# Attention probabilities turned by block transposes on VectorE and a round trip through DRAM, in place of TensorE transposes

## The edit

The four transposes of a unit on TensorE go. VectorE transposes the probabilities in 32x32 blocks into a new tile. SyncE then issues four DMA writes to DRAM, one for each band of 32 partitions, in pieces of 512 B, waits for them, and issues one 256 KB read, which brings the blocks to their places. ScalarE copies the high part from the read tile as before from PSUM, and GpSimd in place of VectorE takes the low part. The scores run three units ahead in place of two, in two PSUM banks, while the probabilities have one buffer in place of two. The order in which SyncE issues its loads, and the slots of the query products, of the last key projections and of the weight splits, are laid out anew.

```diff
-LATE_JOBS = {-2: (28, 29), -1: (30, 31)}
+LATE_JOBS = {-3: (28, 29), -2: (30, 31)}
...
-FIRST_SLOTS = [-8, -8, -7, -7, -6, -6, -5, -5, -4, -4, -3, -3, -2, -1]
-NEXT_ORDER = [("a", 1), ("a", 2), ("a", 6), ("b", 1), ("a", 7), ("b", 2), ("a", 4), ("b", 6),
-              ("a", 5), ("b", 7), ("b", 4), ("a", 3), ("b", 5), ("b", 3)]
+FIRST_SLOTS = [-8, -8, -7, -7, -6, -6, -5, -5, -4, -4, -4, -2, -1, -1]
+NEXT_ORDER = [("a", 1), ("a", 2), ("b", 1), ("b", 2), ("a", 6), ("b", 6), ("a", 7), ("b", 7),
+              ("a", 4), ("b", 4), ("a", 5), ("b", 5), ("a", 3), ("b", 3)]
 NEXT_SLOTS = [0, 0, 1, 1, 2, 2, 3, 3, 4, 4, 5, 5, 6, 7]
-LAST_ORDER = [("a", 1), ("a", 2), ("b", 1), ("b", 2), ("a", 6), ("b", 6), ("a", 7), ("b", 7),
-              ("a", 4), ("b", 4), ("a", 5), ("b", 5), ("a", 3), ("b", 3)]
-LAST_SLOTS = [0, 0, 1, 1, 2, 2, 3, 3, 4, 5, 6, 7, 8, 9]
+LAST_SLOTS = [0, 0, 1, 1, 2, 2, 3, 3, 4, 4, 5, 6, 7, 8]
...
-        prob = sb("prob", [P, 2, H, P])
+        prob = sb("prob", [P, H, P])
+        turned_32 = sb("turned_32", [P, H, H, BLK])
+        pt_raw = sb("pt_raw", [P, 2, H, H, BLK])
...
-        score_ps = ps("score_ps", [P, H * P])
-        pt_ps = ps("pt_ps", [P, H * P])
+
+        pt_kept = nc.dram_tensor("pt_kept", (2, P, H, P), F32, kind="Internal").ap()
+
+        score_ps = ps("score_ps", [P, 2, H * P])
...
+        def by_head(raw):
+
+            return raw.rearrange("p a h i -> p h a i")
+
+        def heads(pt):
+            return pt.rearrange("p (h a i) -> p h a i", h=H, a=H)
...
+            def swap_blocks(t):
+
+                kept = pt_kept[t % 2, :, :, :]
+                sp.wait_ge(turned, t + 1)
+                for a in range(H):
+                    rows = slice(a * BLK, (a + 1) * BLK)
+                    sp.dma_start(kept[:, a, :].rearrange("(c j) x -> j c x", c=H),
+                                 turned_32[rows, :, :, :].rearrange("j c h i -> j c (h i)")).then_inc(pt_out, 16)
+                if t >= 2:
+                    sp.wait_ge(ptlo_stored, t - 1)
+                sp.wait_ge(pt_out, 16 * H * (t + 1))
+                sp.dma_start(pt_raw[:, t % 2, :, :, :].rearrange("p a h i -> p a (h i)"),
+                             kept).then_inc(pt_in[t % 2], 16)
...
+                if unit(u + 3):
+                    swap_blocks(u + 3)
...
+            def pt_low(t):
+                pool.wait_ge(pthi_stored, t + 1)
+                minus(heads(pt_lo[:, :]), by_head(pt_raw[:, t % 2, :, :, :]), heads(pt_hi[:, :]).bitcast(F32)
+                      ).then_inc(ptlo_stored, 1)
...
             def exps(u):
                 par = u % 2
                 act.wait_ge(maxed, u + 1)
+                if u:
+                    act.wait_ge(turned, u)
                 for h in range(H):
-                    last = nc.scalar.activation(prob[:, par, h, :], score_ps[:, h * P:(h + 1) * P], ACT.Exp,
+                    last = nc.scalar.activation(prob[:, h, :], score_ps[:, par, h * P:(h + 1) * P], ACT.Exp,
                                                 bias=neg_max[:, par, h:h + 1],
                                                 accum_out=exp_sum[:, par, h:h + 1])
                 last.then_inc(exped, 1)
 
             def store_pt(t):
-                act.wait_ge(transposed, t + 1)
-                copy(pt_hi[:, :], pt_ps[:, :]).then_inc(pthi_stored, 1)
+                act.wait_ge(pt_in[t % 2], 16 * (t // 2 + 1))
+                if t:
+                    act.wait_ge(attended, t)
+                copy(heads(pt_hi[:, :]), by_head(pt_raw[:, t % 2, :, :, :])).then_inc(pthi_stored, 1)
...
-                minus(pt_lo[:, :], pt_ps[:, :], pt_hi[:, :].bitcast(F32)).then_inc(ptlo_stored, 1)
 
             def normalise(u):
                 par = u % 2
                 dve.wait_ge(exped, u + 1)
                 nc.vector.reciprocal(inv_sum[:, par, :], exp_sum[:, par, :]).then_inc(inverted, 1)
                 dve.wait_ge(inverted, u + 1)
-                nc.vector.tensor_tensor(prob[:, par, :, :], prob[:, par, :, :],
+                nc.vector.tensor_tensor(prob[:, :, :], prob[:, :, :],
                                         inv_sum[:, par, :].unsqueeze(2).to_broadcast([P, H, P]),
                                         ALU.mult).then_inc(normed, 1)
+
+            def turn_blocks(t):
+                dve.wait_ge(normed, t + 1)
+                if t:
+                    dve.wait_ge(pt_out, 16 * H * t)
+                nc.vector.transpose(turned_32[:, :, :, :].rearrange("p c h i -> p h c i"),
+                                    prob[:, :, :].rearrange("p h (c j) -> p h c j", c=H)).then_inc(turned, 1)
...
-                pe.wait_ge(exped, v) if v else pe.wait_ge(*job_freed(0))
+                pe.wait_ge(exped, v - 1) if v >= 2 else pe.wait_ge(*job_freed(v))
                 cols = slice((b % 4) * P, (b % 4 + 1) * P)
                 for h in range(H):
                     q = q_one[:, h, cols] if b < 4 else q_two[g % 2][:, h, cols]
-                    ins = nc.tensor.matmul(score_ps[:, h * P:(h + 1) * P], q, k_t[g % 2][:, b * P:(b + 1) * P],
+                    ins = nc.tensor.matmul(score_ps[:, v % 2, h * P:(h + 1) * P], q, k_t[g % 2][:, b * P:(b + 1) * P],
...
-            def turn_probs(t):
-                pe.wait_ge(normed, t + 1)
-                pe.wait_ge(ptlo_stored, t) if t else pe.wait_ge(*job_freed(1))
-                for h in range(H):
-                    ins = nc.tensor.transpose(pt_ps[:, h * P:(h + 1) * P], prob[:, t % 2, h, :], ident[:, :])
-                ins.then_inc(transposed, 1)
...
-                if unit(u + 2):
-                    scores(u + 2)
-                if unit(u + 1):
-                    turn_probs(u + 1)
+                if unit(u + 3):
+                    scores(u + 3)
```

More of the change, by code:

```diff
@@ L52 @@
                ("a", 4), ("b", 4), ("a", 5), ("b", 5), ("a", 3), ("b", 3)]
-FIRST_SLOTS = [-8, -8, -7, -7, -6, -6, -5, -5, -4, -4, -3, -3, -2, -1]
-NEXT_ORDER = [("a", 1), ("a", 2), ("a", 6), ("b", 1), ("a", 7), ("b", 2), ("a", 4), ("b", 6),
-              ("a", 5), ("b", 7), ("b", 4), ("a", 3), ("b", 5), ("b", 3)]
+FIRST_SLOTS = [-8, -8, -7, -7, -6, -6, -5, -5, -4, -4, -4, -2, -1, -1]
+NEXT_ORDER = [("a", 1), ("a", 2), ("b", 1), ("b", 2), ("a", 6), ("b", 6), ("a", 7), ("b", 7),
+              ("a", 4), ("b", 4), ("a", 5), ("b", 5), ("a", 3), ("b", 3)]
 NEXT_SLOTS = [0, 0, 1, 1, 2, 2, 3, 3, 4, 4, 5, 5, 6, 7]
-LAST_ORDER = [("a", 1), ("a", 2), ("b", 1), ("b", 2), ("a", 6), ("b", 6), ("a", 7), ("b", 7),
-              ("a", 4), ("b", 4), ("a", 5), ("b", 5), ("a", 3), ("b", 3)]
-LAST_SLOTS = [0, 0, 1, 1, 2, 2, 3, 3, 4, 5, 6, 7, 8, 9]
+LAST_SLOTS = [0, 0, 1, 1, 2, 2, 3, 3, 4, 4, 5, 6, 7, 8]
 NQ = len(FIRST_ORDER)
-ORDER = [FIRST_ORDER] + [NEXT_ORDER] * (G - 2) + [LAST_ORDER]
+ORDER = [FIRST_ORDER] + [NEXT_ORDER] * (G - 1)
 IN_SLOT = {}
@@ L67 @@
 RING = 7
+BLK = P // 4
 PAIR = {"a": 0, "b": 1}
@@ L89, in slot_products @@
     return IN_SLOT.get(u, [])
-def stored_late(g, i):
-    return g > 0 and ORDER[g][i] == ("a", 2)
 def build(nc, x, ctx_t, wq, wk, wv, wo, bq, bk, bv, bo, w_base, b_base, lora_a, lora_b,
@@ L219, in build @@
         qy_ps = ps("qy_ps", [P, 2, HALF])
-        job_ps = [score_ps[:, :], pt_ps[:, :], att_ps[:, :], out_ps[:, :]]
+        job_ps = [score_ps[:, 0, :], score_ps[:, 1, :], att_ps[:, :], out_ps[:, :]]
         small_in, ffn_in, bo_in, base_in = (sem(n) for n in ("small_in", "ffn_in", "bo_in", "base_in"))
@@ L256, in build @@
             "scored", "maxed", "exped", "inverted", "normed"))
-        transposed, pthi_stored, ptlo_stored = sem("transposed"), sem("pthi_stored"), sem("ptlo_stored")
+        turned, pthi_stored, ptlo_stored = sem("turned"), sem("pthi_stored"), sem("ptlo_stored")
+        pt_out, pt_in = sem("pt_out"), [sem(f"pt_in{i}") for i in range(2)]
         attended, othi_stored, otlo_stored = sem("attended"), sem("othi_stored"), sem("otlo_stored")
@@ L333, in load_o, with load_k @@
                 sp.dma_start(raw_o[:, h, :], wo[H * g + h, :, :]).then_inc(rawo_in[h], 16)
-            def load_kv(g):
+            def load_k(g):
                 for i in range(2):
-                    s = g // H
                     sp.wait_ge(k_spilled[i], 16 * (g + 1))
-                    sp.wait_ge(vhi_spilled[i], 16 * H * (s + 1))
-                    sp.wait_ge(vlo_spilled[i], 16 * H * (s + 1))
                 if g >= 2:
@@ L344, in load_kv, with load_vs @@
                 sp.dma_start(k_t[g % 2][:, :], k_kept[g, :, :]).then_inc(k_in[g % 2], 16)
+            def load_vs(g):
+                for i in range(2):
+                    s = g // H
+                    sp.wait_ge(vhi_spilled[i], 16 * H * (s + 1))
+                    sp.wait_ge(vlo_spilled[i], 16 * H * (s + 1))
                 if g >= 2:
@@ L395, in _ @@
                 sp.wait_ge(vlo_spilled[i], 16 * B)
-            load_kv(0)
-            for h in range(H):
[L398 to L409, removed]
-                    for h in range(H):
[L411 to L422, removed]
+            load_k(0)
```

(103 more changed lines are left out.)

## What the kernel has to compute

```python
q = (layernorm(x) @ Wq + bq).reshape(B, L, NKV, G, HDIM)   # B 8, L 128, NKV 8, G 4, HDIM 128
scores = einsum('blkgd,bmkd->bkglm', q, k) / sqrt(HDIM)
attn = softmax(scores, axis=-1)
o = einsum('bkglm,bmkd->blkgd', attn, v).reshape(B, L, NHEAD * HDIM)
x = x + (o @ Wo + bo)
x = x + ffn(layernorm(x))
```

## Baseline

| what | value |
|---|---|
| median of 3 runs | 624.45 us (622.35 to 625.74) |
| the profiled execution | 622.92 us, its span 620.8 us |
| TensorE busy over the span | 606.5 us, 98% |
| VectorE, ScalarE, GpSimd busy | 349.2 us (56%), 330.3 us (53%), 240.9 us (39%) |
| TensorE busy between 300 and 400 us | 99.91 us of 100 |
| share of the DMA engines between 300 and 400 us | 0.19, 59 GB/s |
| granted TensorE clock, mean | 0.994 |
| low part of the probabilities on VectorE (L807), x64 | 690 ns each |
| high part of the probabilities on ScalarE (L573), x64 | 599 ns each |
| a 128x512 low part on GpSimd (L441, wo_lo), x32 | 1301 ns each |

### Profiler output for the unedited kernel

The page is one execution under the profiler, slowest core; times in us unless marked ns, Lnnn a source line. Parts: engine busy times, 40 slices in busy tenths (PEclk is TensorE's granted clock), DMA queues, the critical chain, the costliest instruction groups (busy, mean ns, idle before and its releaser), DMA issues.

```text
span 620.8 us, 8951 instructions
## 1 busy us (share of the span) xinstructions
PE 606.5 (98%) x3078; PEld 506.1 (82%) x3078; DVE 349.2 (56%) x607; ACT 330.3 (53%) x971; POOL 240.9 (39%) x276
## 2 busy tenths in 40 slices
PE   7999989999999999999999999999999999989997
PEld 6888878778888888888888888888888888877886
DVE  3376721345565556555555665565556546658874
ACT  4345475455556556555655465555557553544522
POOL 1458988441514253233514241524244110342221
PEclk8999999999999999999999999999999999999999
DMA  8966565081113112300510331113113110200001
GB/s 285 339 194 181 173 192 181 34 302 38 35 69 102 35 35 89 115 1 34 143 63 1 102 103 35 34 69 102 35 35 101 36 54 0 69 2 23 28 35 51
DMA packets 40523, 55.15 MB, mean 89 GB/s; under 512 B 3600, under 2 KB 22032, under 8 KB 40480
## 3 DMA queue, kind: packets, MB, share of 16 engines
q1 hardware_dynamic: 40480, 54.60, 27.7%
HBM read 39.91 MB, written 14.68 MB: 88 GB/s over the span
## 4 chain that ended last, share of the span: by engine, by line
PE 81%; POOL 6%; DVE 5%; DMA 2%; ACT 2%; issue 2%; SPq 1%; ACTq 0%; DVEq 0%; POOLq 0%
PE out_ps L1142 28%; PE score_ps L1110 9%; PE qx_ps L1039 5%; PE qx_ps L1041 5%; PE qx_ps L1040 5%; PE pt_ps L1118 4%; PE qy_ps L1041 3%; PE qy_ps L1040 3%; PE qy_ps L1039 3%; PE att_ps L1039 3%; PE att_ps L1041 3%; POOL xn_lo L441 3%; PE att_ps L1040 3%; PE qy_ps L1214 2%; DVE xt_sum L807 2%
## 5 line engine op out<-in xcount | busy, mean ns | idle before, releaser
L573 ACT ACTIVATE pt_hi<-pt_ps 128x512 fp32r<-128x512 f32 x64 | 38.3, 599 | 148.6 <-PE pt_ps L1118 148.6
L441 POOL TENSOR_TENSOR wq_lo<-sum_q,wq_hi 128x256 fp32r<-128x256 f32 x64 | 46.9, 744 | 145.0 <-ACT wq_hi L573 145.0
L1142 PE MATMUL out_ps<-wo_hi,ot_hi 128*128 128x512 f32 x256 | 101.3, 396 | 1.0 <-POOL wo_lo L441 1.0
L1142 PE MATMUL out_ps<-wo_hi,ot_lo 128*128 128x512 f32 x256 | 100.2, 391 | 0.0
L1142 PE MATMUL out_ps<-wo_lo,ot_hi 128*128 128x512 f32 x256 | 99.6, 389 | 0.0
L662 ACT ACTIVATE prob<-score_ps,neg_max 128x128 f32<-128x128 f32 x256 | 90.7, 374 | 4.1 <-DVE neg_max L866 4.1
L891 DVE TENSOR_TENSOR y<-out_ps,y 128x512 f32<-128x512 f32 x64 | 44.2, 691 | 74.0 <-PE out_ps L1142 73.9
L441 POOL TENSOR_TENSOR wq_lo<-raw_q,wq_hi 128x256 fp32r<-128x256 f32 x48 | 35.5, 745 | 110.3 <-ACT wq_hi L573 110.3
L884 DVE SCALAR_TENSOR_TENSOR ot_lo<-att_ps,bias_v,ot_hi 128x512 fp32r<-128x512 f32 x64 | 48.0, 750 | 34.2 <-ACT ot_hi L673 33.5
L673 ACT ACTIVATE ot_hi<-att_ps,bias_v 128x512 fp32r<-128x512 f32 x64 | 44.3, 691 | 27.7 <-PE att_ps L1041 27.6
L1142 PEld LDWEIGHTS out_ps<-wo_hi,ot_hi 128*128 128x128 f32 x256 | 48.0, 188 | 11.9 <-POOL wo_lo L441 2.0
(11 more groups left out here) (198 smaller groups left out, 1290.4 us busy)
## 6 DMA issues: line engine op xcount, KB each, us to landing
raw_q<-in_wq SPq DMA_DIRECT2D x32, 256.0 KB, 3.3
raw_o<-in_wo SPq DMA_DIRECT2D x32, 256.0 KB, 3.3
vhi_kept<-vst_hi SPq DMA_DIRECT2D x16, 256.0 KB, 3.4
vlo_kept<-vst_lo SPq DMA_DIRECT2D x16, 256.0 KB, 3.0
k_kept<-kst SPq DMA_DIRECT2D x16, 256.0 KB, 2.5
ctx_raw<-in_ctx_t SPq DMA_DIRECT2D x8, 256.0 KB, 6.2
raw_v<-in_wv SPq DMA_DIRECT2D x8, 256.0 KB, 4.6
raw_k<-in_wk SPq DMA_DIRECT2D x8, 256.0 KB, 3.6
```

Source lines behind the costliest of these rows:

```text
L441: return nc.gpsimd.tensor_tensor(dst, a, b, ALU.subtract)
L1142: ins = nc.tensor.matmul(out_ps[:, :], s[:, par, cols], m[:, h, :], start=(h == 0 and i == 0), stop=(h == H - 1 and i == 2))
```

## Measured

The kernel now needs 0.79% less time.

The changed kernel takes 618.91 us (median of 20 runs, 616.34 to 621.36), the kernel before 623.43 us (20 runs). The ratio is 0.9921 with a 95% interval of 0.9907 to 0.9936: faster by 0.8%, about 5 us, and not by the 24 us that were forecast. The time lies 0.9 us above the stated range.

The account below looks back on a forecast made before the run. TensorE was taken to bound the kernel: 624.5 us less 64 x 0.44 = 28 us for the transposes gives about 596, plus 4 us for new waits makes 600 us, 8 in 10 between 592 and 618.

Parts of the forecast that it names:

- the stated range: Time of the whole changed kernel: 8 in 10 between 592 and 618 us, around the predicted 600 us.
- forecast of 28 us off TensorE: Four transposes a unit leave TensorE's chain: 64 x 0.44 = 28 us, nearly all on the path setting the end.
- the trip through DRAM: Between block transpose and high-part copy: issue of four writes, their landing and one read, put at 7 to 8 us.
- The exponentials: On the path from scores to attention product: four exponentials a unit, 4 x (0.37 + 0.21) = 2.4 us.
- a trip of 11 us: Strongest counter-case: small writes queue behind loads, round above 7.9 us a unit, about 645 us; slower by over 0.5%: 0.13.
- if nothing new waits: Condition on the whole kernel's time: 624.5 - 28 = about 596 us, before any allowance for new waits.
- 4 us allowed for all new waits: Allowance for one-product slots and slots where value and key loads share the queue; raises 596 to 600 us.
- one round of the loop: Two units share one probability-buffer round: 6.2 us a unit, against about 6.8 TensorE needs; fits, but barely.

## Review

### Why the forecast of 28 us off TensorE turned into 5

**Right: what the transposes cost and that it lay on the path.** The forecast took 0.44 us a unit for the four transposes on TensorE. In slots where nothing new waits, the step from unit to unit fell from 7.52 to 7.08 us. TensorE's busy time fell by 23 us. The direction, faster, was right.

**Right but priced too high: the trip through DRAM.** It was put at 7 to 8 us. In the regular slots four writes were issued in 1.8 us and landed 1.8 us after their issue, and the read 2.7 us after its own: in one such place the trip ran from the first write at 501.25 us to the issue of the read at 504.41 and its landing about 507.1, 5.9 us. With scores three units ahead that is hidden in the regular slots; neither SyncE's wait for the writes nor their bandwidth (a DMA share of 0.5 in the middle, 0.2 before) held up TensorE there. The Trainium skill, page "DMA: Bandwidth & Descriptors", section on the anatomy of one DMA, gives a fixed cost of about 2.0 us for a DMA on its GpSimd path, most of it completion. The 1.8 us of a 64 KB write issued by SyncE here is close to that. The exponentials were priced too high as well: the forecast added each activation and each read of its sum to 2.4 us, but they overlap, and the four take 1.5 us. One more sum does not come out: for a trip of 11 us the forecast named 645 us, but 0.6 us more in each of 64 units is 38 us, some 663 us. The trip took 5.9 us in the regular slots, so this had no part in the result.

**Wrong: "if nothing new waits", with 4 us allowed for all new waits.** The forecast compared busy sums and one round of the loop, and found every engine well below TensorE. It did not read the order of the work on the in-order engines and queues in the slots that differ from the rule. That is the step that failed. Of the 28 us, 5 were gained, so 23 were lost where 4 had been allowed. Three placements, put right together, give back 14 of the 19 us between forecast and result. Each was also put right alone (the single gains overlap, so they add up to 20 and not 14):

- **The base weights, about 8 us.** In the last group SyncE had to finish the trip of a unit's blocks through DRAM (four writes, the wait for them, one read) before it issued the loads of the base weights. ScalarE idled 9.2 us for them, with the next unit's probabilities, which had arrived, behind them in its list; TensorE idled 9.9 us. With the four loads put ahead of that trip and nothing else changed, the kernel took 610.89 us in place of 618.91. This one misplaced issue is the largest single hole.
- **The subtraction on GpSimd, about 8 us.** GpSimd's busy share of 52% was no danger, its order was: in two slots of each of six groups the low part of the probabilities stood behind four sums and two splits for the next group, and the slot took 7.68 us in place of 7.08. With the subtraction back on VectorE, transposes still off TensorE, the kernel took 610.95 us. All 12 slots took 7.08 us, 7.3 us less, but the slots with one product grew by 3.9 us together; another 5 us came off the last group, where the long stop of TensorE fell from 9.9 to 6.2 us and two units became 1 us shorter each.
- **Loads ahead of the writes at the start, up to 4 us.** Writes of 64 KB that land in 1.8 us elsewhere took up to 7.1 us behind 2.5 MB of loads in the same queue. With 1.5 MB of them, the keys and values of the second group, issued four slots later, the kernel took 614.45 us, 4.1 us less. Its trace shows 1.2 us of that at the start and 1.4 us near the end, far from these loads, so only a part is shown to be theirs.

With all three edits the kernel took 604.79 us, 19 us below the kernel before (ratio 0.9694), against the 24 us of the forecast. So the main cause of the small gain is shown: the transposes were taken off TensorE as counted, and 14 us of the gain went into waits that come from where loads and one subtraction stand in in-order lists. The length of the trip in the regular slots cost nothing.

**What is left is read from the traces and was not tried by itself.** Two parts remain in the kernel with all three edits. At the start it is 4.3 us behind the kernel before when unit 1 is added, though its profiled execution was some 2 us early: TensorE waits 2.0 us for the first probabilities and 4.4 us for the output weights, whose loads SyncE issues only behind the trip of unit 1, and runs at the lower clock behind that. And in the last group the steps of three units take 10.2 us in place of 9.45. The chain of waits of the changed kernel there is VectorE's own list:

```profile
565.47 0.10 DVE inv_sum L926
565.57 0.02 issue
565.59 1.83 DVE prob L928
567.43 0.02 issue
567.45 0.04 DVE turned L936
567.49 0.71 issue
568.19 0.75 DVE ot_lo L941
```

The timeline of VectorE in the kernel before, one round of the same work:

```profile
566.49 0.68 DVE L866 TENSOR_REDUCE neg_max<-score_ps 128x4 f32<-128x512 f32 x1
567.09 0.68 DVE L807 TENSOR_TENSOR pt_lo<-pt_ps,pt_hi 128x512 fp32r<-128x512 f32 x1
568.91 0.29 DVE L807 TENSOR_TENSOR za_stack<-qx_ps,za_stack 32x128 fp32r<-32x128 f32 x1 [1.14 <-ACT za_stack L573]
```

The subtraction that left VectorE had stood where VectorE waits for the exponentials anyway (1.14 us are left over behind it), so taking it away freed nothing. The block transpose that came stands behind the scaling, in the chain, and costs its 0.71 us in full. The busy sums of both are nearly equal; the place is not. That the step stayed at 10.2 us when the subtraction was put back on VectorE fits this.

Against these losses stands a gain that was not forecast either: the last two slots of a group, with one product each, gained 1.45 us together, not 0.88, some 4 us over seven groups. Before the change the first attention matmul of these slots took 0.50 us in the chain of waits in place of 0.23; in the changed kernel it takes 0.23. That this comes from the scores running three units ahead, which gives the probabilities a slot more for their way, is argued and was not tried. With the subtraction back on VectorE most of this gain is gone again, because these slots then take 5.95 to 6.00 us in place of 5.71.

### What to carry to other kernels

When work is taken off the busiest engine, the gain of the regular slot is the easy part; list the slots that are not regular (first fill, change of group, last group) and read in each of them what stands ahead of the new step in every in-order list and DMA queue. A step that moves to an engine at 50% load can still be late, if its new place is behind a burst, and one that leaves a waiting place frees nothing. A blocking wait in the queue that issues the DMA delays every load written behind it: put loads whose buffers are already free ahead of it.

### What the runs showed of the hardware

- A stop of TensorE can cost more than its length, but a low clock near a stop need not come from it. At the start of the changed kernel the granted clock was 0.50, 1.2 GHz, between 134 and 140 us behind a stop of 2.9 us, where the kernel before, with no stop over 0.8 us there, kept 1.00. After the 9.9 us of idling near the end the clock was 0.50 too, and matmuls started 0.43 us apart for about 5 us in place of 0.23. With that stop cut to 1.15 us, the 12 matmuls of the same projection still took 4.51 us, most of them at the lower clock. What stood ahead of the 1.15 us there was the scores of a unit and, ahead of them, 16 very small matmuls in 2.5 us (results 32 or 4 columns wide). The kernel before has the same 16 small matmuls from 539.3 to 541.8 us and no stop at all, and its clock falls behind them; its stretches of 1 us (busy time and instructions of TensorE, weight loads, VectorE, ScalarE, GpSimd, then the granted clock, DMA share and GB/s):

```profile
540.00:541.00 1.00, 1.00 (x7) 0.90 (x8) 0.93 (x3) 0.00 (x0) 0.00 (x0) 1.00 0.00 0
...
543.00:544.00 1.00, 1.00 (x6) 1.00 (x6) 0.11 (x1) 1.00 (x3) 1.00 (x1) 0.50 0.00 0
```

  So a row of very small matmuls went ahead of each fall near the end, with a stop and without one; no run took them out. The Trainium skill, page "TensorE: Matmul & The Clock Gate", section on what is actually happening, says that the default state is throttled and activity releases the throttle; the recovery after the 9.9 us stop agrees, with the numbers just given.
- A block transpose of a 128x512 float32 tile on VectorE takes 0.71 us, with the blocks written in another order than they are read, hardly longer than a plain subtraction of that size (0.69 us). The Trainium skill, page "VectorE: DVE Perf Modes", section on the three transpose paths, says that it gives independently transposed 32x32 blocks and not a 128x128 transpose; this kernel needs its trip through DRAM for just that.
- The subtraction of the same tile takes 1.29 us on GpSimd and 0.68 us on VectorE.
- An operation on VectorE can take much longer while GpSimd works beside it. VectorE's scaling of the probabilities took 0.69 us in regular slots and 1.8 us in three units of the last group, where GpSimd started a 1.3 us addition at the same moment (565.55 and 565.59 us); the kernel before shows 1.8 us there too. This lies in VectorE's chain, so it is a part of the 10.2 us of these units that was already in the 9.45 us before the change. No run moved that addition.
